# Down projection in a phase of its own: two 128-row blocks at a time, seven half-size block products

### What does this kernel compute?

```python
def _layer(x, ...):                                  # x: 16 x 2048 x 1024, float32
    x = layernorm(x + attention(x) @ Wr)
    gate = silu(bitlinear(x, w_gate))                # 1024 -> 4096
    up = bitlinear(x, w_up)                          # 1024 -> 4096
    return layernorm(x + bitlinear(gate * up, w_down))   # 4096 -> 1024
# bitlinear: each row of the activations is rounded to integers -128..127 with a scale of its own,
# the weights to -1, 0, 1 with one scale; the product of the integers is scaled back.
```

### What was edited?

The loop over blocks now ends with gate and up, `quant` and the output projection; down's integer activations (`hqT`) go to DRAM, and the first layer norm's result `y1` too. After the last block a phase of 16 pairs follows. The two blocks of a pair are the row halves of a product, the 4096 inner columns are cut in halves, and so are the 1024 outputs; the 2 x 2 block product is done with seven products of 16 matmuls each (112 a pair, where two blocks took 128). The operands that are sums or differences of activations are made in the phase, two by VectorE and three by GpSimd; those of the weights are made once by GpSimd during the first blocks and kept in DRAM as fp8. Products are added up in three PSUM banks, with sums taken out and back by ScalarE and VectorE. Buffers of the phase lie where the attention's and the gate and up buffers lay. The diff, cut to its core:

```diff
+    k.y1_sc = dram("y1_sc", [SEQS * S, D], F32)
+    k.hqT_sc = [dram(f"hqT_sc{i}", [128, INNER], BF16) for i in range(SEQS * TC)]
+    k.wc_sc = {n: dram(f"wc_sc{n}", [128, OC * D // 4], FP8) for n in (1, 3, 4, 6, 7)}
...
-        m.wd = sb("wd8", [128, OC * D], FP8)
+        m.wq_in = [sb(f"wq_in{i}", [128, 2 * 4 * D], FP8) for i in range(2)]
+        m.wq_out = {n: sb(f"wq_out{n}", [128, 4 * 512], FP8) for n in (1, 3, 4, 6, 7)}
...
+        m.aop = [{n: sb(f"aop{n}{i}", [128, INNER // 2], BF16) for n in (1, 2, 5, 6, 7)}
+                 for i in range(2)]
+        m.su = [sb(f"su{i}", [128, 512], F32) for i in range(2)]
+        m.tmp = [sb(f"tmp{i}", [128, 512], F32) for i in range(2)]
...
+    def load_piece(eng, q, n):
         for i in range(2):
             q.wait_ge(t[f"pst{i}"], 16 * 48)
         q.wait_ge(t["av"], 40 * NU)
-        for c in range(4):
-            sl = slice(c * 8 * D, (c + 1) * 8 * D)
-            eng.dma_start(out=wd[:, sl], in_=k.wT_sc["d"][:, sl]
-                          ).then_inc(t[f"wdl{c}"], 16)
+        q.wait_ge(t["comb"], 5 * (n - 1))
+        for i in range(2):
+            c = (HC * i + 4 * n) * D
+            eng.dma_start(out=m.wq_in[n % 2][:, i * 4 * D:(i + 1) * 4 * D],
+                          in_=k.wT_sc["d"][:, c:c + 4 * D]).then_inc(t[f"win7{n % 2}"], 16)
+    def store_piece(eng, q, n):
+        q.wait_ge(t["comb"], 5 * n + 5)
+        for i in (1, 3, 4, 6, 7):
+            eng.dma_start(out=k.wc_sc[i][:, n * 2048:(n + 1) * 2048], in_=m.wq_out[i]
+                          ).then_inc(t["wst7"], 16)
...
+    def load_product(eng, q, n):
+        q.wait_ge(t["wst7"], 16 * 20)
+        if n in (2, 5):
+            c, j = (0, 0) if n == 2 else (HC, 512)
+            src = k.wT_sc["d"].rearrange("p (oc j) -> p oc j", oc=OC)[
+                :, c:c + HC, j:j + 512]
+            dst = w7[n].rearrange("p (oc j) -> p oc j", oc=HC)
+        else:
+            src, dst = k.wc_sc[n], w7[n]
+        eng.dma_start(out=dst, in_=src).then_inc(t[f"w7{n}"], 16)
...
+    def load_hq(eng, q, p):
+        q.wait_ge(t["hst"], 16 * (2 * p + 2))
+        if p == 0:
+            q.wait_ge(t["wrp"], 2 * NT)
+        if p == 1:
+            q.wait_ge(t["u"], OTILE * NT)
+        q.wait_ge(t["m6"], p - 1)
+        for b, buf in ((2 * p, hqa), (2 * p + 1, hqb)):
+            eng.dma_start(out=buf[p % 2], in_=k.hqT_sc[b]).then_inc(t[f"hl{p % 2}"], 16)
...
+    def store_y1(eng, q, i):
+        q.wait_ge(t["y1"], i + 1)
+        eng.dma_start(out=k.y1_sc[i * 128:(i + 1) * 128, :], in_=zr[i % XR]
+                      ).then_inc(t[f"yst{i % XR}"], 16)
...
+        load(eng, q, 2)
+        store_y1(eng, q, 0)
+        for i in range(NT):
+            if i in (0, 1):
+                load_piece(eng, q, i)
+            if i in (2, 4, 6, 8):
+                store_piece(eng, q, i // 2 - 1)
+            if i in (3, 5):
+                load_piece(eng, q, i // 2 + 1)
+            if i in (12, 14, 16, 18):
+                load_product(eng, q, (3, 4, 1, 5)[i // 2 - 6])
+            if i + 3 < NT:
+                load(eng, q, i + 3)
             if i + 1 < NT:
                 ln1_sync(eng, q, i + 1)
+                store_y1(eng, q, i + 1)
+            if i == NT - 1:
+                for n in (2, 7, 6):
+                    q.wait_ge(t["wrp"], 2 * NT)
+                    load_product(eng, q, n)
+                load_hq(eng, q, 0)
+                load_y1(eng, q, 0)
+                load_y1(eng, q, 1)
             q.wait_ge(t["hq"], i + 1)
             for b in range(2):
                 q.wait_ge(t[f"og{b}"], 32 * 32)
-            q.wait_ge(t["dn"], 2 * i)
+            q.wait_ge(t["hst"], 16 * i)
             eng.dma_start_transpose(
                 hqT.rearrange("p (oc q) -> p oc q", oc=OC), hq
             ).then_inc(t["hqt"], 16)
-        def down(i):
-            s, tc = divmod(i, TC)
-            q.wait_ge(t["y2"], i + 1)
-            eng.dma_start(out=k.y_out[s, tc * 128:(tc + 1) * 128, :],
-                          in_=zr[i % XR]).then_inc(t[f"yst{i % XR}"], 16)
-        load(eng, q, 2)
-        steps(lambda i: load(eng, q, i), nothing, gate_up, down)
-        for i in range(XR):
-            q.wait_ge(t[f"yst{i}"], 16 * len(range(i, NT, XR)))
+            q.wait_ge(t["hqt"], 16 * (i + 1))
+            eng.dma_start(out=k.hqT_sc[i], in_=hqT).then_inc(t["hst"], 16)
+            if i == NT - 1:
+                load_hq(eng, q, 1)
+                load_y1(eng, q, 2)
+                load_y1(eng, q, 3)
+        for p in range(NP):
+            if p + 2 < NP:
+                load_hq(eng, q, p + 2)
+            for b in (2 * p, 2 * p + 1):
+                s, tc = divmod(b, TC)
+                q.wait_ge(t["y2"], b + 1)
+                eng.dma_start(out=k.y_out[s, tc * 128:(tc + 1) * 128, :],
+                              in_=zr[slot(b)]).then_inc(t[f"yo{slot(b)}"], 16)
+            if p + 2 < NP:
+                load_y1(eng, q, 2 * p + 4)
+                load_y1(eng, q, 2 * p + 5)
...
+        def product(p, n, act, bank):
+            if p == 0:
+                q.wait_ge(t[f"w7{n}"], 16)
+            for c in range(HC):
+                ins = eng.matmul(bank, act[:, c * 128:(c + 1) * 128],
+                                 w7[n][:, c * 512:(c + 1) * 512],
+                                 start=n in (1, 3, 4) and c == 0, stop=c == HC - 1,
+                                 skip_group_check=n in (5, 7, 2, 6))
+            ins.then_inc(t[f"m{n}"], 1)
+        def down(p):
+            x, y, z = [k.bank[3 * (p % 2) + i] for i in range(3)]
+            a, b, o = hqa[p % 2], hqb[p % 2], aop[p % 2]
+            half = HC * 128
+            q.wait_ge(t[f"hl{p % 2}"], 32 * (p // 2 + 1))
+            q.wait_ge(t["c11"], p - 1)
+            q.wait_ge(t["c22"], p - 1)
+            product(p, 3, a[:, 0:half], x)
+            product(p, 4, b[:, half:], y)
+            q.wait_ge(t["aop"], 2 * p + 1)
+            q.wait_ge(t["su"], p - 1)
+            product(p, 1, o[1], z)
+            q.wait_ge(t["sv"], p + 1)
+            q.wait_ge(t["aop"], 2 * p + 2)
+            product(p, 5, o[5], x)
+            q.wait_ge(t["aopg"], 3 * p + 1)
+            product(p, 2, o[2], y)
+            q.wait_ge(t["zz"], 4 * p + 1)
+            q.wait_ge(t["aopg"], 3 * p + 2)
+            product(p, 7, o[7], x)
+            q.wait_ge(t["zz"], 4 * p + 2)
+            q.wait_ge(t["aopg"], 3 * p + 3)
+            product(p, 6, o[6], y)
+        for i in range(NT):
+            gate_up(i)
+            if i + 2 < NT:
+                proj(i + 2)
+        q.wait_ge(t["silu"], OTILE * NT)
+        q.wait_ge(t["hc"], OTILE * NT)
+        q.wait_ge(t["onf"], 4 * NU)
+        for p in range(NP):
+            down(p)
...
+        def norm2(p, i):
+            b = 2 * p + i
+            st = (s1, s2)[i]
+            q.wait_ge(t["zz"], 4 * p + 3 + i)
+            eng.activation(junk, zr[slot(b)], AF.Square, accum_out=st[:, 3:4]
                            ).then_inc(t["sq2"], 1)
-            q.wait_ge(t["var2"], i + 1)
-            q.wait_ge(t["y2"], i)
-            eng.activation(s2[:, 8:9], s2[:, 7:8], AF.Sqrt, bias=k.epsc
+            q.wait_ge(t["var2"], b + 1)
+            eng.activation(st[:, 8:9], st[:, 7:8], AF.Sqrt, bias=k.epsc
                            ).then_inc(t["sd2"], 1)
-        steps(nothing, nothing, gate_up, down)
+        for i in range(NT):
+            gate_up(i)
+        for p in range(NP):
+            q.wait_ge(t["u"], OTILE * NT)
+            q.wait_ge(t["c22"], p - 1)
+            q.wait_ge(t["m3"], p + 1)
+            eng.activation(su[p % 2], k.bank[3 * (p % 2)], AF.Copy).then_inc(t["s3"], 1)
+            norm2(p, 0)
+            norm2(p, 1)
...
+        def operand(p, n):
+            a, b, o = hqa[p % 2], hqb[p % 2], aop[p % 2]
+            half = HC * 128
+            q.wait_ge(t[f"hl{p % 2}"], 32 * (p // 2 + 1))
+            q.wait_ge(t["u"], OTILE * NT)
+            q.wait_ge(t[f"m{n}"], p - 1)
+            x, y = {1: (a[:, 0:half], b[:, half:]), 5: (a[:, 0:half], a[:, half:])}[n]
+            eng.tensor_tensor(o[n], x, y, ALU.add).then_inc(t["aop"], 1)
+        def take_in(b, src, j):
+            z = zr[slot(b)]
+            zs = z[:, j * 512:(j + 1) * 512]
+            q.wait_ge(t[f"y1l{slot(b)}"], 16 * (b // 4 + 1))
+            return eng.scalar_tensor_tensor(zs, src, cd[:, b:b + 1], zs, ALU.mult,
+                                            ALU.add, accum_out=col((s1, s2)[b % 2], j))
+        def norm2_a(p, i):
+            mean(eng, q, (s1, s2)[i], "zz", 4 * p + 3 + i)
+        def norm2_b(p, i):
+            variance(eng, q, (s1, s2)[i], "sq2", "var2", 2 * p + i + 1)
+        def norm2_c(p, i):
+            b = 2 * p + i
+            apply(eng, q, (s1, s2)[i], zr[slot(b)], "sd2", "y2", b + 1)
+        def down(p):
+            a, b = 2 * p, 2 * p + 1
+            x, y, z = [k.bank[3 * (p % 2) + i] for i in range(3)]
+            S_, T_ = su[p % 2], tmp
+            if p:
```

(180 more changed lines are left out.)

### What did one profiled run look like?

How to read it: one execution, slowest core, us unless ns; L and a number is a source line. 1 busy time by engine, 2 the same in 40 slices (tenths; PEclk the granted TensorE clock), 3 DMA queues, 4 the chain that set the end, 5 groups by cost and what they waited for, 6 DMA issues and landing times.

```text
span 3882.6 us, 59344 instructions; the slowest of 8 cores (3872.3 to 3882.6 us)
## 1 busy us (share of the span) xinstructions
PE 3808.5 (98%) x21504; PEld 1714.8 (44%) x21504; DVE 2285.4 (59%) x3195; ACT 1399.9 (36%) x1919; POOL 464.4 (12%) x332
## 2 busy tenths in 40 slices
PE   7999999999899999999999999999999999999998
PEld 4445444444344444444443344444444444444443
DVE  5444677665855578854889754555444445554544
ACT  2445343443434634365444422222222222222221
POOL 0111123211212114211225200000000000000000
PEclk9999999999999999999999999999999999999999
DMA  8332343420632346443556342212222222122211
GB/s 189 85 91 82 72 86 92 87 65 31 134 82 88 117 108 137 107 131 110 115 126 128 132 113 59 50 46 58 60 59 59 60 58 50 47 59 60 58 38 41
DMA packets 608208, 327.19 MB, mean 84 GB/s; under 512 B 509616, under 2 KB 567472, under 8 KB 607408
## 3 DMA queue, kind: packets, MB, share of 16 engines
q1 hardware_dynamic: 607920, 323.39, 34.5%
HBM read 193.30 MB, written 46.14 MB: 62 GB/s over the span
## 4 chain that ended last, share of the span: by engine, by line
PE 92%; DVE 3%; issue 2%; DMA 1%; SPq 1%; POOL 0%; ACT 0%; DVEq 0%; ACTq 0%; POOLq 0%
PE psum L1097 23%; PE psum L648 17%; PE psum L692 13%; PE psum L1113 11%; PE psum L667 10%; PE psum L631 8%; PE psum L1080 8%; DVE acc L849 2%; PE psum L704 1%; DMA xs<-x 1%; PE psum L1064 1%; SPq L544 0%; DVE rs L855 0%; DVE xh L818 0%; PE psum L677 0%
## 5 line engine op out<-in xcount | busy, mean ns | idle before, releaser
L849 DVE TENSOR_TENSOR acc<-acc,p 128x1024 f32<-128x1024 f32 x512 | 704.3, 1376 | 316.9 <-ACT p L772 216.7
L692 PE MATMUL psum<-p,vbuf 128*64 128x512 f32 x2560 | 623.7, 608 | 5.0 <-DVE rs L859 5.0
L772 ACT ACTIVATE p<-psum,negC 128x1024 f32<-128x1024 f32 x448 | 479.0, 1112 | 185.8 <-PE psum L667 128.3
L667 PE MATMUL psum<-q,k 64*128 64x512 bf16 x3840 | 483.2, 381 | 15.1 <-ACT p L779 6.3
L1097 PE MATMUL psum<-wg,xqT 128*128 128x512 fp8e4 x2048 | 483.8, 379 | 0.1
L1097 PE MATMUL psum<-wu,xqT 128*128 128x512 fp8e4 x2048 | 483.8, 379 | 0.0
L1113 PE MATMUL psum<-wd,hqT 128*128 128x512 fp8e4 x2048 | 449.4, 380 | 7.0 <-DMA hqT<-hq 7.0
L1256 DVE TENSOR_TENSOR h<-psum,gts 128x512 f32<-128x512 f32 x256 | 176.8, 691 | 423.6 <-ACT gts L1142 240.1
L631 PE MATMUL psum<-wv,XT 128*128 128x256 bf16 x3072 | 354.7, 275 | 21.2 <-DMA XT<-xl 21.1
L648 PE MATMUL psum<-XT,wk 128*128 128x512 bf16 x1536 | 345.1, 381 | 6.2 <-POOL wk L920 6.2
L631 PEld LDWEIGHTS psum<-wv,XT 128*128 128x128 bf16 x3072 | 299.0, 99 | 100.4 <-issue 54.9
(11 more groups left out here) (100 smaller groups left out, 3081.7 us busy)
## 6 DMA issues: line engine op xcount, KB each, us to landing
pw<-Wg SPq DMA_DIRECT2D x64, 512.0 KB, 4.0
pw<-Wu SPq DMA_DIRECT2D x64, 512.0 KB, 4.2
pw<-Wd SPq DMA_DIRECT2D x64, 512.0 KB, 4.3
xs<-x SPq DMA_DIRECT2D x32, 512.0 KB, 4.3
z<-x SPq DMA_DIRECT2D x32, 512.0 KB, 4.8
y<-z SPq DMA_DIRECT2D x32, 512.0 KB, 2.6
wst<-Wv SPq DMA_DIRECT2D x16, 512.0 KB, 6.6
wst<-Wk SPq DMA_DIRECT2D x16, 512.0 KB, 5.9
```

What stands on the lines that cost most here:

```text
L667: ins = eng.matmul(out[h], K[a][hp, kc * 128:(kc + 1) * 128], Q[b][hp, qt * 512:(qt + 1) * 512], start=ph == 0, stop=ph == 2 and not diag)
L692: ins = eng.matmul(k.bank[4 + n % 2][hp, :], vbuf[(u // 2) % 2][:, col:col + 64], ring[T % RING][:, h * 512:(h + 1) * 512], start=kc == 0, ...
L772: eng.activation(ring[T % RING], both, AF.Exp, bias=k.negC, scale=0.125).then_inc(t["exp"], 1)
L849: eng.tensor_tensor(a, a, ring[T % RING], ALU.add).then_inc(t["acc"], 1)
```

### What were the times without the change?

| | |
|---|---|
| median of 3 runs | 3885.73 us |
| profiled execution: time / span of the trace | 3884.36 us / 3882.6 us |
| TensorE busy, share of span | 3808.5 us, 98% |
| VectorE / ScalarE / GpSimd busy | 2285.4 / 1399.9 / 464.4 us |
| chain of waits, shares by line: gate and up L1097 / down L1113 / output projection L1080 | 23% / 11% / 8% |

### Faster or slower?

The kernel now needs 1.8% more time.

The kernel became slower: two executions took 3944.48 and 3960.48 us, against 3882.84 to 3885.73 us before, a ratio of 1.0175 with a 95% interval of 1.0126 to 1.0225. (Executions in which a die ran at a lower clock throughout, which the kernel before has too, are left out; the bare median of all four executions, 4165.69 us, contains them.)

What follows compares the result with a forecast made beforehand. TensorE was taken to bound the feed-forward part. The terms summed as 3885.7 - 56 - 9 + 33 + 9 + 2 = 3865 us, the 2 for a longer tail, with a range of 3836 to 3908 us.

Steps and rivals of the forecast that it cites:

- GpSimd's three operands, near 5 us each, fit.: In a later pair of the phase, 24.5 us of matmuls, GpSimd's three operands, near 5 us each, fit.
- the forecast's 2.5 us: In a later pair, the time for each of VectorE's two operands of 2048 columns, ending with two additions near 17.5 us.
- 0.6 us a pair: Loss counted in a later pair, where VectorE ends just when product seven wants its operands; 9 us in all.
- 5 us in each pair, 3931 us: Slower case: loads land late or GpSimd slows VectorE, 5 us in each of 15 pairs instead of 0.6, 3931 us.
- Without down in the step, the loop should stay full.: In the block loop, TensorE stays full; `quant` ends about 8 us after gate and up, behind some 10 us of output projection.
- The bad beginning, 33 us: At the phase's start, late loads for pairs 0 and 1 cost 30 us, and slow clocks after them 3.
- An eighth of down, 56 us: In down's 449.4 us of matmuls, seven products for eight take away an eighth, 56 us.
- 9 us at the end: At down's end, the 7.0 us wait for the last transpose and the slow start after it go: 9 us.
- its 9 us for the later pairs: In the later pairs of the phase, 0.6 us lost a pair, 9 us in all.

### Why was the prediction wrong?

**The main cause.** The forecast was 3865 us, a gain of 21 us; the kernel took 3944 to 3960 us. What it lost was lost because GpSimd got operations of 4 to 5 us that ran while VectorE worked, and a VectorE operation with two operands in SBUF, or a scaling from SBUF to SBUF, that starts while one runs stands until it ends. With the same GpSimd work cut in pieces of 0.66 us, the median core fell from 3940.9 us to 3850.9 us; with that work moved to VectorE it fell to 3849.6 us. Both show the same 90 us. The Trainium skill says it on the page "SBUF — State Buffer", section "Who interferes with whom": a VectorE instruction with two inputs in SBUF and a GpSimd instruction that reads SBUF exclude each other for a whole instruction, and so do a VectorE instruction in a mode that uses both its ports and a GpSimd instruction. The traces here agree: VectorE's addition of two SBUF operands took 1.2 us or 4.3 to 5.1 us, its addition with an operand in PSUM 0.68 us either way. They differ in one point, told in the last section: beside short GpSimd instructions in a row, the hold lasted at times for many of them and not for one.

**"GpSimd's three operands, near 5 us each, fit."** This is the step that failed. Their size was right (4.0 to 5.1 us), and 15 us do fit into 24 us. But whether they fit was asked of GpSimd alone. What counted was what else they stop: VectorE's two operands, which take 1.2 us each alone, half of the forecast's 2.5 us, mostly took 4.3 to 5.1 us, and a layer norm's scaling 4.6 us in place of 0.8. The evacuation that product seven needs came behind them. The forecast gave 0.6 us a pair; on the slowest core the starts of pairs 1 to 15 stood 28.8 us apart in the mean, against 24.17 us once GpSimd was idle: 4.6 us a pair, 65 us in 14 pairs (3.6 us a pair in the median of the eight cores). Of these 46 us are waits (60.7 for that evacuation in the whole phase, less 15.0 in pair 0) and the rest, some 19 us, is nearly all the slow clock behind them. The way in which it could go slower was named and sized nearly as it came (5 us in each pair, 3931 us), but the range ended at 3908 us, below it.

**"Without down in the step, the loop should stay full."** The forecast looked at `quant` and the output projection, where it was right: from 2600 to 3400 us TensorE had no gap. It did not look at the twenty combinations of weights, which run on GpSimd in the first eight steps. In a step they held four operations of VectorE's first layer norm one after the other, so that the multiplication that frees gate's and up's banks came late: 31 us of waits, and 38 us in all with the clock (the loop took 1235.2 us; with the combinations on VectorE 1197.0 us). No term of the sum stood for this.

**The bad beginning, 33 us.** The mechanism was right, and the size nearly. Pair 0 waited 9.25 us for its activations and 15.0 us because VectorE stood 17.6 us for pair 1's load, with product seven's evacuation behind it: 24 us, where 30 were forecast. Some 3 us of the 15.0 are GpSimd's too, since an operand of 4.47 us stood between that load and the evacuation; with GpSimd's work in pieces the wait was 12.7 us. A third wait of 7.15 us, for VectorE's first addition in the phase, is GpSimd's again: it is gone in both runs in which VectorE makes the operands. The slow clock in pair 0 took 7 us, not 3 (53.2 us from start to start, less 24.2 and less the 22.2 us of waits inside). With all of GpSimd's work on VectorE the beginning cost the 33 us that were forecast: 12.7 and 15.5 us of waits and 5 us of slow clock, though VectorE then made five operands there and not two.

**An eighth of down, 56 us, and 9 us at the end.** Right, and shown by the run in which GpSimd does nothing in the feed-forward part: a pair took 24.17 us, so 16 pairs 387 us in place of 449, and no wait was left at the end. That kernel took 0.9919 of the time before, some 31 us less (26 us less by the median core), about what the sum gives without its 9 us for the later pairs. So the scheme gains what was counted, and the loss was in who made its operands.

### What carries over to other kernels?

Before work is handed to GpSimd, ask which VectorE operations will run beside it, and what stands behind them in VectorE's order: here 1.2 us became up to 5, and 65 us of the slowest core's time in the pairs hung on it. If the work must be there, try it in pieces: with the same elements in pieces of 0.66 us this kernel took 90 us less, though some operations stood through a whole row of them. And VectorE may be the cheaper place even when it is the busier engine, since an addition of 2048 bf16 columns took 1.2 us there and 4.05 us on GpSimd.

### What had not been expected of the hardware

A VectorE operation does not always get in between two pieces. With GpSimd's operations cut into pieces of 256 columns, one addition of a single column, 0.16 us elsewhere, took 10.85 us beside a row of pieces:

```profile
2279.68 16.73 POOL L1537 TENSOR_TENSOR wq_out<-wq_in 128x256 fp8e4<-128x256 fp8e4 x28
...
2285.58 10.85 DVE L1312 TENSOR_TENSOR columns<-columns 128x1 f32<-128x1 f32 x1
...
2297.80 3.41 PE L1199 MATMUL psum<-wu,xqT 128*128 128x512 fp8e4 x8 [6.76 <-DVE h L1396]
```

It ended with the row, at 2296.4 us, and cost TensorE 6.76 us. It was not alone: each of the eight cores has one such operation of a single column in the loop, held 5.7 to 10.9 us. In the pairs it was the evacuation with both operands in SBUF that was held, for 4.7 to 5.4 us in five places of this core, seven or eight pieces at a time; with an operand in PSUM it never was (mean ns after the bar, 26 of each):

```profile
L1451 DVE SCALAR_TENSOR_TENSOR z<-tmp,columns,z 128x512 f32<-128x512 f32 x26 | 45.2, 1739 | 2.7
...
L1451 DVE SCALAR_TENSOR_TENSOR z<-psum,columns,z 128x512 f32<-128x512 f32 x26 | 19.5, 749 | 38.0 <-PE psum L1213 38.0
```

Yet the operands of 2048 columns waited at most half a microsecond in the same run. What decides between the two was not tried and stays open. One column was held longer than two thousand, so a small operation is not safe from it.
